# The thought stage of an eight-core decoder kernel: last token by a product, first gate in the cross tail, centred state, turns behind the means

## The chip, the cores and the metric

The kernel runs on 8 cores of one Trainium2 chip. Each core works on 2 of the 16 samples, with no exchange between cores. The metric is the time of one execution in microseconds (us), that of the slowest core. A core has TensorE (PE in the profile; its weight loads are PEld), VectorE (DVE), ScalarE (ACT), GpSimd (POOL) and SyncE (SP, which here issues all DMAs).

## The reference, cut to what matters

A decoder of two layers on x (16 samples, 128 tokens, 512 features), each sublayer followed by a layer norm. The change touches the feed-forward of the first layer, the end of the sublayer ahead of it and the start of the one behind it:

```python
x = _layernorm(x + _L0_xattn_ref(...))                 # cross attention, eps 1e-5
# _L0_ffn_ref(x), D = 512, H = 2048, K_STEPS = 4, eps 1e-6
x_norm = layer_norm(x, in_gamma, in_beta)
thought = x_norm[:, -1, :] @ agg_w + agg_b
for _ in range(K_STEPS):
    t = layer_norm(thought, pn_gamma, pn_beta)
    t = jax.nn.gelu(t @ d1_w + d1_b, approximate=False)
    thought = thought + (t @ d2_w + d2_b)
broadcast = (thought @ bc_w + bc_b)[:, None, :]
gate = jax.nn.sigmoid(x @ gate_w + gate_b)
out = layer_norm(x + gate * broadcast, out_gamma, out_beta)
x = _layernorm(x + out)
# then the attention of the second layer, a WKV recurrence, and a feed-forward
# whose weights w1, w2 are made ternary, with a scale for each row
```

## The kernel before, in words

`build` (L1888) runs four programs one after the other, each a block of its own: an engine begins the next block when all engines have ended the one before. They are the first attention, `layer0_cross_attention` (L500), `thought` (L833) and `second_layer` (L1351). Within a block each engine has a queue in program order and waits on semaphores.

The cross attention walks over 16 double steps p from -2 to 19. The last ones are a tail: TensorE weighs the last values (L648) at p = 16 and 17, and projects the last outputs, y6 and y7 (L611), at 16 and 18. ScalarE copies between the two (L701), VectorE adds the result to x2 (L763), takes the statistics (L768 to L770), GpSimd makes 1/sqrt of the variance (L89 and L91, in a helper), VectorE normalises (L774). SyncE has loaded the thought stage's weights d1, d2, agg and gate there already.

The thought stage holds the state of the core's two samples as eight columns (four chunks of 128 features, two samples). Its parts in order:
- TensorE turns x2 for both samples (L1045), ScalarE copies it to xT (L1151), VectorE takes the last tokens out (L1279). `first_norm` (L1216): mean by a product with a matrix of 1/512 (L1049), centring, square, variance (L1052), GpSimd's power, scaling, gamma and beta.
- `square` (L1004) multiplies by agg. ScalarE copies the result to `parts` with a sum of each row (`keep_parts`, L1125); `sum_parts` (L996) adds the groups and turns them; `pick_sums` (L1234) and L1065 give the mean.
- Four steps l. `centre` (L1239): state, mean, centred state, its square, the scaled token tT. TensorE: variance product (L1070), the up product with d1 (L1080, 64 records in the trace), turns of h (L1089), the down product with d2 (L1101). ScalarE copies h (L1158) and does the Gelu (L1161). VectorE's `activations` (L1264) apply 1/deviation and bias before the Gelu. The variance goes through GpSimd.
- In between, as work that fills gaps, a quarter k = l-1 of w1 and w2 is made ternary in each step. ScalarE sums absolute values (`sum1` L1137, `sum2` L1144), VectorE makes scales (`scale` L1173) and rounds (`round1` L1184, `round2` L1189), GpSimd narrows to bf16 (`narrow`, L985), TensorE turns (`turn_ternary` L1030, "before" or "behind" the down product), VectorE clips to -1..1 (`keep_ternary` L1193). SyncE loads the rows at the stage's start (`rows`, L947), the first 1 MB of w1 first. In ScalarE's queue `sum1(0, ...)` stands ahead of `keep_parts(0)` (L1152, L1153).
- The gate product x2 @ gate is cut into 16 pieces (`gate`, L1015), spread over the waits up to l = 2; VectorE adds its bias (`gated`, L1211).
- At the end: last state (L1311), `square` with bc, two row products that spread it over 128 tokens (L1121), and VectorE's half = 0.5 bcb + row (L1321).

The second layer starts with ScalarE's tanh on the gates (L1609), VectorE's product and sum with x2 (L1747, L1749), statistics, and GpSimd's x2 + out_beta (L1696); then the normalisations (L1754, L1757, L1762), the turn of x3 and the query product (L1491). Its weights are issued by SyncE at its start (L1461). `ORDER` (L1330) fixes in which order the two samples take turns on each engine.

Of the kernel before, what the change touches and what calls it, by code (L numbers as in the profile page):

```python
# [6 lines left out]
F32 = mybir.dt.float32  # L7
# [16 lines left out]
class Bank:  # L24
# [23 lines left out]
    def read(self, b, use):  # L48
        return b * self.drains + self.after[use] + START

# [449 lines left out]
def layer0_cross_attention(nc, dram, x1, x2, cross, cross_in, d1, d1_in, d2, d2_in, early, early_in, W, second_in, ident):  # L500
# [6 lines left out]
    with ExitStack() as ctx:  # L507
# [18 lines left out]
        rs = sb("rs2", [128, B])  # L526

# [31 lines left out]
        xs = [[Bank(ctx, nc, f"xs{i}{e}", [(f"s{t}", 1) for t in range(i, STEPS, 2)]) for e in range(2)] for i in range(2)]  # L559
# [10 lines left out]
        n2_rstd = Steps(ctx, nc, "norm2_gpsimd", "eps rstd")  # L570
# [25 lines left out]
        def _(pe):  # L596
# [54 lines left out]

            pe.wait_ge(cross_in, 5 * 16)
            for p in range(FIRST, LAST):
# [13 lines left out]
                if 0 <= p - 2 < DOUBLES:  # L667
                    u, half = divmod(p - 2, 2)
                    weigh(u, 2 * half)
                    weigh(u, 2 * half + 1)  # L670

        @block.scalar
        def _(act):
# [29 lines left out]
            for p in range(FIRST, LAST):  # L703
                ahead = 0 <= p + 1 < DOUBLES
                now = 0 <= p < DOUBLES
                if p >= 4 and p % 2 == 0 and (p - 4) // 2 < UNITS:
                    output((p - 4) // 2)
                if ahead:
# [17 lines left out]
        def _(dve):  # L726
# [51 lines left out]
            for p in range(FIRST, LAST):  # L778
# [25 lines left out]
                for b in last_add(p):  # L804
                    moments(b)

        @block.gpsimd
        def _(pool):
            pool.memset(power[:], -0.5).then_inc(made, 1)
            pool.wait_ge(made, 1)  # L810
            for p in range(FIRST, LAST):
# [6 lines left out]
                for b in last_add(p):  # L818
                    reciprocal_deviation(pool, n2.sem, n2.at(b, "moments"), n2_rstd, b, st[:, b, 7:8], rs[:, b:b + 1],
                                         power[:, 0:1], 1e-5, tick)  # L820

# [11 lines left out]
def thought(nc, dram, W, x2, xT, half, ident, identb, d1, d2, d1_in, d2_in, early, early_in, second_in):  # L833
# [6 lines left out]
    with ExitStack() as ctx:  # L840
# [19 lines left out]
        base = sb("base", [128, NC * B])  # L860
        xc = sb("xc", [128, NC * B])
        xn = sb("xn", [128, NC * B])
        sq = sb("sq", [128, NC * B])
        mu = sb("mu", [128, B])
# [3 lines left out]
        base_mean = sb("base_mean", [128, B])  # L868
# [18 lines left out]
        def bank(name):  # L887
            return ctx.enter_context(nc.psum_tensor(name, [128, 512], F32))

        stats_b, turn0, turn1, up0, up1, part0, part1, tw = (bank(n) for n in  # L890
                                                             "stats turned0 turned1 up0 up1 part0 part1 tw".split())
# [3 lines left out]
        turned, up, part = (turn0, turn1), (up0, up1), (part0, part1)  # L895

# [7 lines left out]
        first = Steps(ctx, nc, "first_vector", "th mu xc sq var xn xg t")  # L904
        chain = Steps(ctx, nc, "thought_vector", "picked0 picked1 th mu xc sq t var z0 z1")
        kept = Steps(ctx, nc, "thought_bases", "base base_mean")
        fixed_ready, bias_ready = sem("fixed_means"), sem("up_bias")
        deviation = Steps(ctx, nc, "thought_gpsimd", "eps rstd")
        mean_full, var_full, fixed_full, sum_full, row_full = (sem(n + "_filled") for n in "mean var fixed_mean sum row".split())
# [1080 lines left out]
```

## Time and profile before

| | |
|---|---|
| time, median of the shown runs | 468.93 us (467.28 to 488.41) |
| the profiled execution's own time | 470.1 us |
| its span, slowest core | 468.1 us (cores: 462.7 to 468.1) |
| busy in the span | PE 82%, PEld 51%, DVE 54%, ACT 39%, POOL 21% |
| mean granted TensorE clock | 0.91 of full speed |

Times in the rows count from the start of the slowest core's span. A row of the timeline gives start, duration, engine, line, operation, output<-input with shapes, how many instructions were merged, and in brackets the idle time of the engine ahead of it and what ended it.

### The profile page before, as it was taken

The page shows a single profiled execution, that of the slowest core. Times are in us where ns is not written, and L with a number is a line of the kernel's source. Part 1 is how long each engine was busy: PE and PEld are TensorE (multiplying, and loading weights), DVE is VectorE, ACT ScalarE, POOL GpSimd, SP SyncE. Part 2 cuts the span into 40 slices and gives each one's busy share as a digit, 9 for nine tenths or more (in the row PEclk, how much of TensorE's full clock was granted, in tenths as well). Part 3 has the DMA queues.
Part 4 walks back from the last instruction along what each step waited for, and adds up shares of the span by engine and source line. Part 5 has one row for each costly group of instructions (what it writes and reads, how often), then busy time and mean ns, then how long its engine had stood idle before and what let it go on. Part 6 is the DMA issues. An engine that isn't in the chain of part 4 may idle for free. (4 is left out here: it accounts for less than half of the span.)

```text
span 468.1 us, 6701 instructions; the slowest of 8 cores (462.7 to 468.1 us)
## 1 busy us (share of the span) xinstructions
PE 383.4 (82%) x2428; PEld 238.1 (51%) x2428; DVE 252.2 (54%) x557; ACT 184.8 (39%) x500; POOL 98.6 (21%) x176
## 2 busy tenths in 40 slices
PE   5989999998799999999975899998269797256554
PEld 5667767764244444445342666665159473254122
DVE  0135343433486675667541247764834743899763
ACT  2324322230276555656541463531221830902361
POOL 1101211111044424243421043331540001010001
PEclk9899999999899999999998799988759887578788
DMA  7997000000599500000000993500560000000001
GB/s 191 251 291 270 2 1 0 0 1 1 170 306 321 218 1 1 0 1 0 1 1 6 302 304 93 189 30 28 188 216 1 1 1 0 0 2 0 0 1 45
DMA packets 9463, 40.21 MB, mean 86 GB/s; under 512 B 1988, under 2 KB 3160, under 8 KB 6872
## 3 DMA queue, kind: packets, MB, share of 16 engines
q1 hardware_dynamic: 8600, 39.63, 27.2%
q8 instruction: 20, 0.33, 0.3%
q10 hardware_dynamic: 832, 0.17, 0.2%
q14 instruction: 11, 0.09, 0.1%
HBM read 39.26 MB, written 0.53 MB: 85 GB/s over the span
## 5 line engine op out<-in xcount | busy, mean ns | idle before, releaser
L817 POOL TENSOR_SCALAR px<-px,xinv 128x512 f32<-128x512 f32 x64 | 43.1, 691 | 75.4 <-DVE xinv L738 75.4
L683 ACT ACTIVATE px<-xs,xmax 128x512 f32<-128x512 f32 x64 | 43.7, 687 | 32.0 <-DVE xmax L733 32.0
L733 DVE TENSOR_REDUCE xmax<-xs 128x1 f32<-128x512 f32 x64 | 41.0, 683 | 26.9 <-PE xs L625 26.9
L633 PEld LDWEIGHTS xt<-identf,px 128*128 128x128 f32 x256 | 28.5, 141 | 21.4 <-issue 19.4
L633 PE MATMUL xt<-identf,px 128*128 128x128 f32 x256 | 34.2, 275 | 3.8 <-ACT pT L677 3.4
L625 PE MATMUL xs<-kx,qx 64*128 64x512 f32 x128 | 31.8, 615 | 0.7 <-ACT qx L693 0.7
L648 PE MATMUL xo<-pT,vx 128*64 128x512 f32 x128 | 30.8, 604 | 0.9 <-DVE x L763 0.9
L397 ACT ACTIVATE pa<-pa,amax 128x128 f32<-128x128 f32 x32 | 12.4, 390 | 45.9 <-DVE amax L466 45.9
L300 PE MATMUL y<-wo,oaT 128*128 128x512 f32 x64 | 29.0, 596 | 0.8 <-DVE oaT L474 0.8
L89 POOL TENSOR_SCALAR rstd<-moments 128x1 f32<-128x1 f32 x10 | 3.6, 364 | 117.5 <-DVE moments L1731 117.5
L493 POOL TENSOR_SCALAR pa<-pa,ainv 128x128 f32<-128x128 f32 x32 | 11.3, 372 | 74.9 <-DVE ainv L470 74.9
L743 DVE COPY pT<-xt 128x512 f32<-128x512 f32 x32 | 22.1, 690 | 8.8 <-PE xt L633 8.2
L625 PEld LDWEIGHTS xs<-kx,qx 64*128 64x128 f32 x128 | 11.0, 186 | 19.9 <-issue 19.0
L677 ACT ACTIVATE pT<-xt 128x512 f32<-128x512 f32 x32 | 19.1, 596 | 3.6 <-PE xt L633 3.6
L985 POOL TENSOR_SCALAR wb<-w_rows 128x2048 bf16<-128x2048 f32 x8 | 15.2, 1897 | 18.1 <-DVE w_rows L1186 9.8
L474 DVE COPY oaT<-ot 128x512 f32<-128x512 f32 x8 | 5.5, 691 | 23.6 <-PE ot L288 23.6
L1621 ACT ACTIVATE p_h<-p_h,pmax 128x128 f32<-128x128 f32 x32 | 12.3, 387 | 14.6 <-DVE pmax L1776 14.6
L300 PEld LDWEIGHTS y<-wo,oaT 128*128 128x128 f32 x64 | 11.5, 190 | 12.6 <-issue 11.5
L1080 PE MATMUL up<-d,tT 128*32 128x256 f32 x256 | 16.3, 412 | 0.0
L648 PEld LDWEIGHTS xo<-pT,vx 128*64 128x64 f32 x128 | 8.0, 136 | 15.9 <-issue 15.6
L419 DVE COPY kT<-pr 128x512 f32<-128x512 f32 x8 | 5.5, 691 | 18.3 <-PE pr L245 18.3
L240 PE MATMUL pr<-latT,wq 96*128 96x256 f32 x64 | 14.5, 380 | 0.4 <-issue 0.4
(319 smaller groups left out, 798.2 us busy)
## 6 DMA issues: line engine op xcount, KB each, us to landing
d<-dram_d_in SPq DMA_DIRECT2D x2, 4096.0 KB, 28.9
w_rows<-dram_w_in SPq DMA_DIRECT2D x8, 1024.0 KB, 6.3
wo<-dram_wo_in SPq DMA_DIRECT2D x1, 3072.0 KB, 27.4
wo<-dram_wo_in SPq DMA_DIRECT2D x2, 1024.0 KB, 16.7
rows<-dram_rows_in SPq DMA_DIRECT2D x1, 1280.0 KB, 25.9
early_square<-dram_agg_in SPq DMA_DIRECT2D x1, 1024.0 KB, 7.0
gate<-dram_gate_in SPq DMA_DIRECT2D x1, 1024.0 KB, 21.8
early_square<-dram_bc_in SPq DMA_DIRECT2D x1, 1024.0 KB, 11.2
```

What stands on the lines that cost most here:

```text
L240: mm = pe.matmul(bank.t[:, j * B * T:(j + 1) * B * T], wq[:, c, n:n + DN], latT[:, c].rearrange("p b t -> p (b t)"), start=(c == 0), stop= ...
L300: mm = pe.matmul(y[b].t[:], oaT[:, b, h, :], wo[:, h, :], start=(h == 0), stop=(h == H0 - 1))
L625: pe.matmul(bank.t[:], q[own(e), u % 2, i * 128:(i + 1) * 128], k[own(e), u % 2, :], start=True, stop=True)\
L633: mm = pe.transpose(xt[e].t[:, m * 128:(m + 1) * 128], px[:, t % 4, e, m * 128:(m + 1) * 128], ident[:])
L648: mm = pe.matmul(xo.t[own(e), :], v[:, b, m, n:n + DX], pT[:, u % 2, e, m, :], start=(m == 0), stop=(m == 3))
L677: act.activation(pT[:, u % 2, 0, :, i * 128:(i + 1) * 128], xt[0].t[:].rearrange("p (m q) -> p m q", m=4), ACT.Copy)\
L683: act.activation(px[:, t % 4, e, :], bank.t[:], ACT.Exp, bias=xmax[:, t % 4, e:e + 1], accum_out=xsum[:, t % 4, e:e + 1]).then_inc(bank.dr ...
L733: dve.tensor_reduce(xmax[:, t % 4, e:e + 1], bank.t[:], X, ALU.max, negate=True).then_inc(x_max[e], 1)
L743: dve.tensor_copy(pT[:, u % 2, 1, :, i * 128:(i + 1) * 128], xt[1].t[:].rearrange("p (m q) -> p m q", m=4))\
L817: pool.tensor_scalar(tile, tile, xinv[:, t % 4, e:e + 1], 1.0, ALU.mult, ALU.mult).then_inc(x_norm[e], 1)
L985: pool.tensor_scalar(out[:], rows[k % 2][:], -MAGIC, 1.0, ALU.add, ALU.mult).then_inc(low, 1)
L1080: mm = pe.matmul(up[i][n * PAD:(n + 1) * PAD, 0:HALF], tT[:, c, :], d1[:, c, n * D + i * HALF:n * D + (i + 1) * HALF], start=(c == 0), sto ...
```

## The change

- The last token of each sample is picked by a product of x2 with a column of the identity that GpSimd has scaled by a second 1/deviation; the column comes from the variance of the cross norm. The first norm in the thought stage is then only gamma and beta. The first sample's pick, its turn (copied by ScalarE to x1) and its gate product (16 records, into a bank `gate_bank` kept open across the blocks) move into the cross stage's tail.
- `centre` works on a state whose constant part is centred already (`centred_base`, `fixed`), so the mean is subtracted straight from the product's bank; the variance product moves between the two halves of up.
- `sum_parts` and the means are cut in halves; the ternary turns "behind" move from behind the down product to behind the means, the scales' turn between the halves of the sum; the last ternary turns go to the very end, and ScalarE clips them by Sign.
- The second sample's gate is eight pieces, one, two, one and four of them. ScalarE loads Gelu's table at the start and does tanh on a gate in steps 2 and 3; VectorE mixes by steps (`spare`): (tanh + 1) times bcb/2 plus x2 in steps 2 and 3, x2 + out_beta in step 4, the rest behind the row products.
- The second layer starts with the statistics.

The diff, cut:

```diff
 (cross stage, TensorE)
+            def first_sample():
+                token, turned = xs[0][0], xs[0][1]
...
+                for c in range(NC):
+                    mm = pe.transpose(turned.t[:, c * 128:(c + 1) * 128], x2[:, 0, c * 128:(c + 1) * 128], ident[:])
+                mm.then_inc(turned.filled, 1)
...
+                for c in range(NC):
+                    mm = pe.matmul(token.t[:, c:c + 1], x2[:, 0, c * 128:(c + 1) * 128], last["column"][:, 0:1], start=True, stop=True)
...
+            def first_gate():
...
+                for i in range(2):
+                    for c in range(NC):
+                        pe.matmul(gate_bank[:, i * 256:(i + 1) * 256], x1[:, 0, c * 128:(c + 1) * 128],
+                                  W["gate"][:, c, i * 256:(i + 1) * 256], start=(c == 0), stop=(c == NC - 1))
...
+                if p - 2 == DOUBLES - 1:
+                    first_sample()
+            first_gate()
 (cross stage, GpSimd: second_deviation after each reciprocal_deviation: variance, eps2, pow, last)
 (thought stage, TensorE)
+            for c in range(NC):
+                mm = pe.matmul(stats[:, c:c + 1], x2[:, 1, c * 128:(c + 1) * 128], last["column"][:, 1:2], start=True, stop=True)
+            mm.then_inc(fixed_full, 1)
...
             for l in range(1, K_STEPS + 1):
-                sum_parts(l - 1)
...
+                sum_half(l - 1, 0)
+                if l > 1:
+                    turn_scales(l - 2)
+                sum_half(l - 1, 1)
...
+                mean_half(l, 0)
+                mean_half(l, 1)
+                if l == 1:
                     gate(2)
-                pe.wait_ge(chain.sem, chain.at(l - 1, "sq"))
-                pe.matmul(stats[:, NC * B:2 * NC * B], mean_of[:], sq[:], start=True, stop=True).then_inc(var_full, 1)
...
+                else:
+                    turn_ternary(l - 1, "behind")
...
+                    if i == 0:
+                        pe.wait_ge(chain.sem, chain.at(l - 1, "sq"))
+                        pe.matmul(stats[:, NC * B:2 * NC * B], mean_of[:], sq[:], start=True, stop=True).then_inc(var_full, 1)
+                turn_h(l, 0)
                 if l == 1:
+                    gate(1)
+                turn_h(l, 1)
+                if l == 1:
+                    gate(4)
 (VectorE, centre)
+                dve.tensor_tensor(by_chunk(xc[:]), by_chunk(shifted[:]), per_token(means), ALU.subtract).then_inc(*chain.did("xc"))
...
+                if l > 1:
+                    keep_ternary(l - 1, "behind")
+                dve.wait_ge(var_full, l)
...
+            def mix_bias(b):
+                dve.wait_ge(gate_done, b + 1)
+                dve.scalar_tensor_tensor(half[:, b, :], W["tg"][:, b, :], 1.0, bcb[:], ALU.add, ALU.mult).then_inc(mixing, 1)
+                dve.wait_ge(mixing, 2 * b + 1)
+                dve.tensor_tensor(half[:, b, :], half[:, b, :], x2[:, b, :], ALU.add).then_inc(mixing, 1)
...
                 keep_ternary(l, "before")
                 round2(k)
+                spare(l)
 (second layer, VectorE)
                 yield "mix"
-                dve.wait_ge(scalar_did.sem, scalar_did.at(0, "tanh"))
-                dve.scalar_tensor_tensor(r, tg[:, b, :], 1.0, hb[:, b, :], ALU.add, ALU.mult).then_inc(*mine.did("gsum"))
-                after("gsum")
-                dve.tensor_tensor(r, r, x2[:, b, :], ALU.add).then_inc(*mine.did("mixed"))
-                after("mixed")
-                moments(r, "")
+                moments(mix[:, b, :], "")
```

## Rows read from the trace of the kernel before

**Rows 1.** Timeline, tail of the cross stage and first operation of the thought stage.
```profile
245.56 3.65 PE L648 MATMUL xo<-pT,vx 128*64 128x512 f32 x16 [0.87 <-DVE x L763]
...
250.00 1.10 PE L611 MATMUL xo<-oT,wox 128*128 128x512 f32 x2 [0.78 <-ACT oT L701]
...
253.34 0.55 POOL L91 TENSOR_TENSOR rs<-rs,power_x 128x1 f32<-128x1 f32 x1
...
254.79 1.94 PE L1045 MATMUL up<-identf,x 128*128 128x128 f32 x8 [3.70 <-PEq L507]
```

**Rows 2.** Timeline, start of the last stage.
```profile
329.41 1.15 ACT L1609 ACTIVATE tg<-tg 128x512 f32<-128x512 f32 x2 [3.06 <-PEq L840]
...
330.04 2.48 POOL L1696 TENSOR_TENSOR base<-x,rows 128x512 f32<-128x512 f32 x2
330.07 3.00 DVE L1747 SCALAR_TENSOR_TENSOR residual<-tg,half_broadcast 128x512 f32<-128x512 f32 x1 [0.94 <-ACT tg L1609]
...
337.13 0.72 DVE L1754 SCALAR_TENSOR_TENSOR residual<-residual,moments,rows 128x512 f32<-128x512 f32 x1
...
345.76 5.56 PE L1491 MATMUL bank<-x3T_uk,wq 128*128 128x128 f32 x32
```

**Rows 3.** Timeline, thought stage to the first down product.
```profile
261.55 0.63 ACT L1141 ACTIVATE gone<-w_rows 128x512 bf16<-128x512 f32 x1 [4.19 <-DMA w_rows<-dram_w_in]
...
264.88 1.54 PE L1024 MATMUL tw<-gate,x 128*128 128x256 f32 x6
...
265.07 0.20 ACT L1131 ACTIVATION_READ_ACCUMULATOR parts<-part 128x1 f32 x1
...
266.26 0.95 PE L1001 MATMUL turned<-pick,parts 128*128 128x2 f32 x8
...
269.16 3.66 PE L1080 MATMUL up<-d,tT 128*32 128x256 f32 x64
...
274.99 3.66 PE L1101 MATMUL part<-d,hT 128*32 128x256 f32 x64
```

**Rows 4.** Windows: stretch, length, busy PE PEld DVE ACT POOL (instructions), granted clock, DMA share, GB/s.
```profile
261.00:263.10 2.10, 2.10 (x6) 1.18 (x4) 0.50 (x5) 1.55 (x5) 0.00 (x0) 0.50 0.98 281
...
310.00:312.00 2.00, 2.00 (x24) 1.06 (x20) 1.90 (x7) 0.39 (x1) 0.00 (x0) 0.50 0.01 1
```

**Rows 5.** Timeline, step 3 and the up product of step 4.
```profile
295.80 3.66 PE L1080 MATMUL up<-d,tT 128*32 128x256 f32 x64
...
298.12 1.67 DVE L1186 TENSOR_SCALAR w_rows<-w_rows,winv 128x512 f32<-128x512 f32 x4
...
299.87 0.36 DVE L1274 SCALAR_TENSOR_TENSOR z<-turned,rstd,bias 128x8 f32<-128x8 f32 x2
...
301.23 3.66 PE L1101 MATMUL part<-d,hT 128*32 128x256 f32 x64
...
302.10 1.28 DVE L1190 TENSOR_SCALAR w_rows<-w_rows,winv 128x2048 f32<-128x2048 f32 x1
...
304.60 1.09 DVE L1237 TENSOR_SCALAR picked<-pick,row_sum 128x2 f32<-128x2 f32 x2 [1.23 <-ACT parts L1131]
...
307.27 0.16 DVE L1252 TENSOR_TENSOR mu<-stats,base_mean 128x2 f32<-128x2 f32 x1 [0.28 <-PE stats L1065]
...
308.20 5.35 PE L1080 MATMUL up<-d,tT 128*32 128x256 f32 x64
```

**Rows 6.** Timeline, narrowing and last rounding of step 2.
```profile
288.19 1.90 POOL L985 TENSOR_SCALAR wb<-w_rows 128x2048 bf16<-128x2048 f32 x1 [3.36 <-DVE w_rows L1186]
...
289.69 1.48 DVE L1190 TENSOR_SCALAR w_rows<-w_rows,winv 128x2048 f32<-128x2048 f32 x1
```

**Rows 7.** Timeline, last square product.
```profile
324.02 1.86 PE L1009 MATMUL part<-early_square,tT 128*32 128x256 f32 x16
```

**Rows 8.** DMA issues from 200 us on: KB each, us from issue to landing.
```profile
wq<-dram_wq_in SPq DMA_DIRECT2D x1, 1024.0 KB, 8.1
```

More of the change, by code:

```diff
@@ L830, with thought @@
 CONSTS = 7
-def thought(nc, dram, W, x2, xT, half, ident, identb, d1, d2, d1_in, d2_in, early, early_in, second_in):
+def thought(nc, dram, W, x2, last, xT, half, ident, identb, d1, d2, d1_in, d2_in, early, early_in, second_in, tw):
     with ExitStack() as ctx:
@@ L863, in thought @@
         sq = sb("sq", [128, NC * B])
-        mu = sb("mu", [128, B])
         var = sb("var", [128, B])
@@ L1242, in centre @@
                 if l == 1:
-                    dve.tensor_tensor(by_chunk(thT[:]), by_chunk(sums), per_feature(agg_b), ALU.add).then_inc(*chain.did("th"))
+                    dve.tensor_tensor(by_chunk(shifted[:]), by_chunk(sums), per_feature(fixed[:, 0, :]), ALU.add)\
+                        .then_inc(*chain.did("shifted"))
+                else:
+                    after(kept, l - 2, "centred")
+                    dve.tensor_tensor(shifted[:], sums, centred_base[:], ALU.add).then_inc(*chain.did("shifted"))
@@ L1244, in centre @@
+                if l == 1:
+                    dve.tensor_tensor(by_chunk(thT[:]), by_chunk(sums), per_feature(agg_b), ALU.add).then_inc(*kept.did("th"))
                 else:
                     after(kept, l - 2, "base")
-                    dve.tensor_tensor(thT[:], sums, base[:], ALU.add).then_inc(*chain.did("th"))
-                dve.wait_ge(mean_full, l + 1)
-                if l == 1:
-                    dve.tensor_scalar(mu[:], means, fixed_mean[:, 0:1], None, ALU.add).then_inc(*chain.did("mu"))
-                else:
-                    after(kept, l - 2, "base_mean")
-                    dve.tensor_tensor(mu[:], means, base_mean[:], ALU.add).then_inc(*chain.did("mu"))
@@ L1262, in centre @@
                     .then_inc(*chain.did("var"))
+                after(kept, l - 1, "th")
+                dve.tensor_tensor(by_chunk(base[:]), by_chunk(thT[:]), per_feature(d2_b), ALU.add).then_inc(*kept.did("base"))
             def activations(l, i):
@@ L1605, in sample @@
                 done, mine = vector[b], scalar[b]
-                yield "gate"
-                act.activation(tg[:, b, :], tg[:, b, :], ACT.Tanh, scale=0.5).then_inc(*mine.did("tanh"))
                 yield "mixed_norm"
```

307 lines of the change are left out of this document (173 added, 134 removed).

## The prediction

> **What bounds the kernel now.** I read the spans and granted clocks of the cores first, then the timeline of the slowest core around the changed stage, then the granted clock of short stretches. The span is 468.1 us on the slowest core and the execution took 470.1; the shown runs have a median of 468.93, so the profiled execution stands 1.2 us above it. I make the sum on the profiled one and take its difference off the median. The thought stage starts at 254.75, just ahead of its first transposes [rows 1], and ends at 329.4, where the last stage's tanh stands [rows 2]: 74.6 us. No engine is full in it. It is one dependent chain: a product of a matrix with two tokens (64 records, 3.66 us), a copy, a turn, a few operations on eight columns, the next product [rows 3]. A removed operation is worth something only where it ends last. TensorE runs at 2.4 GHz (granted 1.00) while it is busy and falls to 1.2 (0.50) after it has stood idle: behind 3.7 us of idling its transposes at 254.79 took 1.94 [rows 1], and at 263 it was still at 0.50 [rows 4]. At 308.20 the same 64 records took 5.35 us, through another stretch at 0.50 [rows 4, 5]. A change that empties TensorE can pay for it there.
>
> **A, the tail of the cross stage.** Between the last weighing (ends 249.2) and the last output product at 250.00, which waited for ScalarE's copy [rows 1], TensorE now does four transposes and four one-column products. The transposes cost 0.5 us at the high clock, half of what they would at the low one (1.94 for eight, so 0.97 for four); the products with their 8 weight loads 0.95, as the sum at 266.26 [rows 3]; the change of tile shape I put at 0.4, from the gap between up (last record issued at 299.0) and the turn behind it, which lets VectorE start at 299.87 [rows 5]. The output product and its chain come 1.0 us later. Behind it stand 16 records of the gate at 0.26 (six took 1.54 [rows 3]), from 252.1 to 256.3. GpSimd adds four small operations, one a power of 0.55 [rows 1], to its old last one: about 1.4 us, to 256.3 too. The block ends when both do. The thought stage starts at 256.6: +1.85 (1.2 to 2.8; at the low clock the gate alone would add 4).
>
> **B, from there to the end of the first product of 64 records.** The first norm loses two means, a variance and a power, and the gate leaves the way of the agg product, which can start 2.1 us into the stage. But its result passes through ScalarE's copies, and ahead of these in ScalarE's queue stand four sums over the first 1 MB of w1. They waited for the load until 261.55, 6.8 us into the stage, and took 2.6; the copies came right behind, the second one's sum being read at 265.07 [rows 3]. Nothing in the diff moves the load or the sums. So the copies stay 9.5 us into the stage, and the shorter norm is hidden by a load. What is won lies behind the copies: no gate ahead of the sums (266.26, a microsecond after the copy), no gate operation ahead of the picks, one step less on VectorE between mean and product. The product would start 12.55 us in instead of 14.4 (269.16) and, with the variance inside it (loads and the two changes of tile shape, 0.75), end at 16.95 instead of 18.1: -1.1 at the high clock. But TensorE, which the gate kept busy, now idles from 4.2 to 10 us into the stage, longer than the 3.7 us of [rows 1], and five us of gate did not bring the high clock back before 263 [rows 4]. At the low clock the sums, means and two gate pieces cost 2.4 us more, and the product 1.7 if it is caught for as long as at 308.20. Bounds -1.1 and +5. I take +1.9, near the middle.
>
> **C, to the second product.** Five gate pieces stand before the down product where three stood: it starts 2.8 us behind the end of the up product, before 2.2 (274.99 less 272.8 [rows 3]). From its start to the second up product it was 8.4 us, as three gate pieces (1.5) and two more (1.1) stood in the way; now about 6.0. In sum -1.8 (-2.4 to -1.0).
>
> **D, steps 2 and 3.** Before, a step lasts 12.40 us (295.80 to 308.20): activations at +4.07, down at +5.43, mean at hand at +11.5 (307.27), next up [rows 5]. After it, the ternary turns go behind the means into the old gap, and half of the sums ahead of them: the mean is at hand 5.35 us behind the down product instead of 6.0, the next up 6.15 behind it instead of 6.97. But the variance inside up costs TensorE 0.75, and VectorE's queue now waits for it at up +2.65: only then come the scales (0.9) and four roundings (1.67 [rows 5]), so the activations start at +5.45 and the down product at +6.15. Gain and loss cancel: 12.3. And VectorE gets a mixing step behind its last rounding, two operations of 0.7 with two SBUF inputs each. What such an operation does beside GpSimd the rows show: one that takes 0.7 took 3.00, until GpSimd's two additions (2.48) were over [rows 2], and a rounding of 1.28 [rows 5] took 1.48 when it began within GpSimd's narrowing of 1.90 [rows 6]. That narrowing is released by the last rounding. It will be waiting when the first mixing operation ends, and the second one then waits until it is over, 3.1 us behind the rounding; the picks, queued behind, wanted to start 1.2 us behind it (302.10 + 1.28 to 304.60 [rows 5]). The second pick is 1.6 us late, and the mean with it, of which the turns take back 0.4: 13.55 a step, +2.3 for both. Bounds -0.3 (no blocking) and +4.
>
> The Trainium skill (SBUF — State Buffer, "Who interferes with whom") says of the ports that VectorE shares with GpSimd: "Issue order, not op shape, decides who blocks." By that rule the narrowing, once in, stops the second mixing operation fully; without it D would be -0.2. The trace agrees: 3.00 us at 330.07, behind an addition that began at 330.04.
>
> **E, from the fourth up product to the last square product.** Before 15.8 us (308.20 to 324.02 [rows 5, 7]), 1.7 of it low clock, as the last ternary turns stood ahead of the square product. Now it follows the last addition at once. That addition waits for two bias additions in VectorE's queue, of which GpSimd holds the second as above: 12.2 us, with half of a low stretch 13.0. -2.8 (-3.9 to -1.9).
>
> **F, from the square product to the end of the stage.** Before 5.35 (324.02 to 329.4 [rows 2, 7]). Now two turns come first, and the row products are done at 3.35 and 4.3; VectorE does four operations of 0.7 instead of two, to 6.5. The last ternary turns and ScalarE's two Sign copies of 1024 columns, which I put at 1.1 each (0.63 for 512 at 261.55 [rows 3], and no more than double), go to 7.1. End at 7.35: +2.0 (1.0 to 3.3).
>
> **G, the last stage.** Gone are the tanh, 3.00 + 0.7 for the first sample's product and sum, 0.6 + 0.7 for the second's, and GpSimd's additions that stretched the first [rows 2]. The statistics start at once; the first centring comes 2.1 us into the stage, before 7.75 (337.13): -5.6. Late next would be the query product, at 10.7 us instead of 16.4 (345.76); its weights are issued 0.9 us in and land 8.1 later [rows 8], at 9.0, so the gain is whole. Bounds -5.8 and -4.7 (a load 2.6 us later).
>
> **Sum**: 1.85 + 1.9 - 1.8 + 2.3 - 2.8 + 2.0 - 5.6 = -2.15 us. 470.1 becomes 467.95; from the median of 468.93, 466.8.
>
> **The rivals.** *No blocking*: mixing and narrowing run side by side. For it: no row shows an operation with two SBUF inputs beside GpSimd's narrowing, and the rounding at 289.69 lost only 0.2 us [rows 6]; against it [rows 2]. D becomes -0.2 and E 0.9 less: 463.4. *High clock or early load*: for it, TensorE is busy until 4.2 us into the stage; against it [rows 1, 4]. B becomes -1.1: 463.8 (a first load that lands 2 us earlier gives 464.8). *Both, and F no dearer than +1.0*: 459.4 or less. On the other side *the low clock decides*: TensorE waits longer at the load, and in each step for VectorE, so the first product falls wholly into the low clock (+1.6 more) and those of steps 2 and 3 are caught too, 1.7 each. The sum becomes +2.85: 471.8. It decides once the low clock costs 2.15 us more than I put in; for it [rows 4], against it that the products of steps 2 and 3 ran at the high clock. That the change does less than it says, the shortened norm behind a load, is in the forecast.
>
> **How the numbers follow.** Forecast 0.42; no blocking 0.18; high clock or early load 0.14; both 0.09; low clock decides 0.17. A measurement of this kernel tells about 2%, 9.4 us, from no change, so only the case of both reaches faster; with some room for a term I got wrong 0.12. Slower by 2% is above 478.3, beyond what the low clock gives: 0.03. Within: 0.85. Range: from below the case of both to above that of the low clock, 458 to 473.
>
> **What would show it.** A thought stage that starts near 256.6; ScalarE's first copy still 9.5 us into it, behind the four sums; a granted clock of 0.50 before the first up product; VectorE idle at the variance and its activations 5.4 us behind up; a second mixing operation of some 2 us, not 0.7; the first centring 2 us into the last stage. Wrong would be a first copy 6 us in (then B is worth -4), mixing operations all of 0.7, or a query product that waits for its load.

## The result, and the profile after

The changed kernel takes 464.79 us (median of 4 runs, 462.95 to 465.68), the kernel before 468.71 beside it. The ratio on record is 0.9891, 95% interval 0.9859 to 0.9924; the two medians as they stand give 0.9916. The forecast was 466.8 with a range of 458 to 473. The gain is 0.8 to 1.1%, within what was called no change, and real by its interval. The profiled execution took 465.32 us. Some executions, of both kernels and of the experiments below, ran with TensorE of some cores slowed in the cross stage, so whole times are compared only between executions without it, and otherwise the text compares lengths inside the thought stage, mainly on cores that were not slowed.

The spans of the cores, after:

```profile
core 0: 463.3 us, clock 0.909
...
core 3: 458.5 us, clock 0.923
core 4: 455.5 us, clock 0.918
...
core 7: 455.0 us, clock 0.918
```

Before they lay between 462.7 and 468.1. Cores 2, 4 and 7 gained more than core 0, and the slowest core alone counts.

The timeline of core 0 after, tail of the cross stage (this answers [rows 1]):

```profile
248.96 1.10 PE L622 MATMUL xo<-oT,wox 128*128 128x512 f32 x2
249.90 3.62 PE L685 MATMUL gate_bank<-gate,x 128*128 128x256 f32 x16
...
252.90 0.55 DVE L816 TENSOR_SCALAR x<-x,st,rs 128x512 f32<-128x512 f32 x1 [1.01 <-POOL rs L98]
252.97 0.60 POOL L858 TENSOR_SCALAR again<-st,rs 128x1 f32<-128x1 f32 x1
...
254.58 0.26 POOL L864 TENSOR_SCALAR last_token<-identf,again 128x1 f32<-128x1 f32 x1
...
255.15 0.20 POOL L1034 MEMSET mean_of<- 128x128 f32 x1 [0.31 <-POOLq L515]
```

The gate product ends at 253.52, GpSimd's last operation at 254.84, and the thought stage starts 0.3 behind the later of the two: GpSimd sets it. The first of GpSimd's four added operations took 0.60 on all eight cores. A `tensor_scalar` of the same shape took 0.19 in this chain (at 253.66), so most likely it waited for VectorE's normalisation, which began 0.07 earlier and ended at 253.45.

The same core, from the first load to the first up product (answers [rows 3]):

```profile
261.87 0.63 ACT L1218 ACTIVATE gone<-w_rows 128x512 bf16<-128x512 f32 x1 [4.06 <-DMA w_rows<-dram_w_in]
...
264.33 0.36 ACT L1208 ACTIVATE parts<-part 128x256 f32<-128x256 f32 x1
...
264.93 1.84 PE L1060 MATMUL turned<-pick,parts 128*128 128x2 f32 x8 [4.80 <-ACT parts L1208]
...
269.47 3.64 PE L1163 MATMUL up<-d,tT 128*32 128x256 f32 x32
...
273.40 1.93 PE L1163 MATMUL up<-d,tT 128*32 128x256 f32 x32
```

ScalarE still waits for w1 until 6.7 us into the stage and copies at 9.2. TensorE sat idle for 4.8 us ahead of the sums, which then took 1.84 where they took 0.95 [rows 3]; the first half of the up product took 3.64 and the second 1.93. The windows after of core 0 show the level (columns as in [rows 4]): 1.2 GHz in the first, 2.4 in the second, and both in the third.

```profile
269.50:273.10 3.60, 3.60 (x34) 1.42 (x33) 0.00 (x0) 0.00 (x0) 0.00 (x0) 0.50 0.99 330
273.10:286.00 12.90, 12.90 (x175) 8.62 (x173) 10.66 (x32) 7.02 (x19) 4.71 (x4) 1.00 0.60 220
...
296.80:302.60 5.80, 5.80 (x69) 2.89 (x68) 2.88 (x13) 0.38 (x1) 1.05 (x2) 0.71 0.39 161
```

Step 2 of core 0 and the up product of step 3 (answers [rows 5, 6]):

```profile
284.17 1.93 PE L1163 MATMUL up<-d,tT 128*32 128x256 f32 x32
...
286.46 0.17 DVE L1350 TENSOR_REDUCE var<-stats 128x2 f32<-128x8 f32 x1 [1.18 <-PE stats L1169]
...
289.01 0.62 DVE L1365 SCALAR_TENSOR_TENSOR z<-turned,rstd,bias 128x8 f32<-128x8 f32 x4
...
290.05 3.66 PE L1183 MATMUL part<-d,hT 128*32 128x256 f32 x64
...
292.19 0.67 DVE L1371 SCALAR_TENSOR_TENSOR half_broadcast<-tg,bcb 128x512 f32<-128x512 f32 x1
292.46 2.16 POOL L1047 TENSOR_SCALAR wb<-w_rows 128x2048 bf16<-128x2048 f32 x1 [1.27 <-DVE w_rows L1274]
292.90 2.26 DVE L1373 TENSOR_TENSOR half_broadcast<-half_broadcast,x 128x512 f32<-128x512 f32 x1
...
295.08 0.34 DVE L1322 TENSOR_SCALAR picked<-pick,row_sum 128x2 f32<-128x2 f32 x2
...
296.80 3.45 PE L1163 MATMUL up<-d,tT 128*32 128x256 f32 x32
```

The wait for the variance and the blocked second mixing operation are both there: 2.26 us instead of 0.67 for the first. GpSimd's narrowing stretched from 1.90 to 2.16 as well, since it was released while the first mixing operation ran.

ScalarE's last copy of the thought stage, and the first centring and the query product of the last one, which starts at 330.31 (answers [rows 2]):

```profile
329.06 1.02 ACT L1249 ACTIVATE w2q<-up 128x1024 bf16<-128x1024 bf16 x1
...
332.44 0.72 DVE L1847 SCALAR_TENSOR_TENSOR residual<-half_broadcast,moments,rows 128x512 f32<-128x512 f32 x1
...
341.07 1.27 PE L1595 MATMUL bank<-x3T_uk,wq 128*128 128x128 f32 x5
```

The stage by its terms, all from starts and ends of such rows; the thought stage of before lasts 74.6 us on core 3, of after 75.2 on core 0:

| term | forecast | measured (core 0 after less core 3 before) |
|---|---|---|
| A, last weighing to start of thought | +1.85 | 5.53 to 7.41: +1.9 |
| B, start to end of first up | +1.9 | 18.08 to 20.20: +2.1 |
| C, to second up | -1.8 | 10.58 to 8.84: -1.7 |
| D, steps 2 and 3 | +2.3 | 24.80 to 27.19: +2.4 |
| E, fourth up to last square | -2.8 | 15.82 to 12.45: -3.4 |
| F, last square to stage end | +2.0 | 5.35 to 6.50: +1.15 |
| G, stage end to query product | -5.6 | 16.39 to 10.76: -5.6 |
| sum | -2.15 | -3.2 |

The slowest core's span fell by 4.8 (468.1 to 463.3): 3.2 from the terms, and 1.5 because its cross stage ran 1.5 ahead in this execution (the last weighing ends at 247.7 instead of 249.2). The medians differ by 3.9. The other cores tell more, but only of the thought stage: from the start of the query product to the end it was 122.2 us on core 0 and 118.4 on core 3, so the spans above differ through that part too. Before, the thought stage lasted 74.2 to 74.9 on all eight. After, 74.1 to 75.5 on cores 0, 1, 3, 5 and 6, where ScalarE's wait for w1 ended 5.6 to 7.5 us into the stage, and 71.0 to 71.4 on cores 2, 4 and 7 (4.9 to 5.4). The copy comes 2.46 behind the end of that wait on every core, so a late load moves everything behind it. The low clock adds to that: on those three cores the up product of step 4 takes 4.12, on the others 5.0 to 5.6. On core 1, whose wait ended only 0.2 later than core 2's, the stage is 2.7 longer, nearly all of it low clock. On the late cores 0, 3, 5 and 6 the wait ended 1.4 to 2.2 later than core 2's, and the stage is 3.6 to 4.1 longer. The mean of the eight stages fell from 74.7 to 73.6.

### The profile page after: what moved, and what is told of

It is laid out like the page before. It is cut to its first block and busy times, and to the rows that moved or that the text cites. A ratio compares the mean times of both kernels' runs of the same rounds, so it can differ in the third digit from the quotient of the medians.

```text
span 463.3 us, 6738 instructions; the slowest of 8 cores (455.0 to 463.3 us)
## 1 busy us (share of the span) xinstructions
PE 386.6 (83%) x2438; PEld 239.6 (52%) x2440; DVE 254.6 (55%) x557; ACT 186.6 (40%) x503; POOL 98.8 (21%) x180
## 5 line engine op out<-in xcount | busy, mean ns | idle before, releaser
L775 DVE TENSOR_REDUCE xmax<-xs 128x1 f32<-128x512 f32 x48 | 30.2, 683 | 26.9 <-PE xs L636 26.9
L722 ACT ACTIVATE px<-xs,xmax 128x512 f32<-128x512 f32 x48 | 32.7, 685 | 27.3 <-DVE xmax L775 27.3
L500 POOL TENSOR_SCALAR pa<-pa,ainv 128x128 f32<-128x128 f32 x32 | 11.3, 372 | 74.9 <-DVE ainv L477 74.9
L1163 PE MATMUL up<-d,tT 128*32 128x256 f32 x256 | 20.0, 467 | 0.0
L636 PE MATMUL gate_bank<-kx,qx 64*128 64x512 f32 x32 | 16.3, 589 | 0.0
```

The source lines that it names most:

```text
L636: pe.matmul(bank.t[:], q[own(e), u % 2, i * 128:(i + 1) * 128], k[own(e), u % 2, :], start=True, stop=True)\
L722: act.activation(px[:, t % 4, e, :], bank.t[:], ACT.Exp, bias=xmax[:, t % 4, e:e + 1], accum_out=xsum[:, t % 4, e:e + 1]).then_inc(bank.dr ...
L775: dve.tensor_reduce(xmax[:, t % 4, e:e + 1], bank.t[:], X, ALU.max, negate=True).then_inc(x_max[e], 1)
L1163: mm = pe.matmul(up[i][n * PAD:(n + 1) * PAD, 0:HALF], tT[:, c, :], d1[:, c, n * D + i * HALF:n * D + (i + 1) * HALF], start=(c == 0), sto ...
```

## The experiments

All are built on the changed kernel, except the eighth. "Stage" is the length of the thought stage; "step" is from one up product's start to the next.

**Mixing ahead of the rounding.** Theory: the order in VectorE's queue sets the block, so a mixing step placed ahead of the rounding is over when the narrowing is released.

```diff
                 keep_ternary(l, "before")
+                if l > 1:
+                    spare(l)
                 round2(k)
-                spare(l)
+                if l == 1:
+                    spare(l)
```

> The changed kernel, but in steps 2, 3 and 4 VectorE does its extra pair (mixing, and the two additions of out_beta) ahead of its last rounding instead of behind it. In the changed kernel the pair took 0.67 + 2.26 us beside GpSimd's narrowing, which the last rounding releases. My theory (the narrowing blocks the second operation, and the picks queue behind it): the pair now takes 0.7 to 0.9 + 0.7, the picks of steps 2 and 3 start when their sums are ready, 0.9 us earlier each, the last addition 0.8 earlier; the stretch from the thought stage's start to its end falls by 2.4 us (1.8 to 3.0) on every core, the time from 464.8 to about 462.4. Rival (the picks are late through the amount of VectorE's work, not through a blocked port): the rounding now stands where the pair stood, the stretch keeps its length within 0.4 us.

Both mixing operations ran free (0.81 and 0.69 us), and the step gained nothing: the rival's number came true, though not for its reason. The timeline of core 1 of this kernel, step 2:

```profile
290.72 1.90 POOL L1047 TENSOR_SCALAR wb<-w_rows 128x2048 bf16<-128x2048 f32 x1 [2.66 <-DVE w_rows L1274]
...
291.16 1.48 DVE L1322 TENSOR_SCALAR picked<-pick,row_sum 128x2 f32<-128x2 f32 x1 [0.49 <-ACT parts L1208]
```

An operation on two columns, 0.23 us elsewhere, took 1.48 and ended with the narrowing. The way from the down product to the next up was 6.99 us at its best and 7.67 on core 1, against 6.75 at its best after; stages 71.2 to 75.6. I had expected 2.4 us: missed. The block is not the mixing operation's; here it fell on the next operation that VectorE started beside the narrowing. That suggests a cure on GpSimd's side, which the fifth experiment tries.

**The copies ahead of the four sums.** Theory: the load of w1 hides the shortened norm (B). Rival: something else keeps the copies late.

```diff
-            sum1(0, range(4))
             keep_parts(0)
+            sum1(0, range(4))
```

> The changed kernel with two lines of ScalarE's queue exchanged: the copies of the agg product stand ahead of the four sums over w1's first rows, which wait for their load. My theory (the shortened first norm is hidden behind that load): the first copy starts 3 to 4 us into the thought stage instead of 7.4 to 10.0, and the stage shortens by 5 us (3 to 6; not the whole, as ScalarE still does the sums over w2 ahead of its copies of h, and VectorE waits for bcb's load before its picks in step 1); time 460. Rival (what holds the first up product is the low clock of TensorE and the work around it, not the queue): the copy moves, but the stage shortens by less than 1 us.

Timeline of core 0 of this kernel, whose stage starts at 254.9:

```profile
257.80 0.38 ACT L1208 ACTIVATE parts<-part 128x256 f32<-128x256 f32 x1 [0.50 <-PE part L1094]
...
262.08 1.93 PE L1163 MATMUL up<-d,tT 128*32 128x256 f32 x32
262.12 0.63 ACT L1218 ACTIVATE gone<-w_rows 128x512 bf16<-128x512 f32 x1 [2.99 <-DMA w_rows<-dram_w_in]
...
266.01 1.91 ACT L1224 ACTIVATE gone<-w_rows 128x2048 bf16<-128x2048 f32 x1 [1.33 <-DMA w_rows<-dram_w_in]
...
267.92 0.64 ACT L1238 ACTIVATE h<-up 128x256 f32<-128x256 f32 x2
```

The copy comes 2.9 us into the stage instead of 9.2, the first up product 7.2 in instead of 14.3 (5.8 to 9.5 on cores 0 to 5). Stages: 67.4 to 68.6 on cores 0 to 3, 71.9 on core 4 and 69.8 on core 5. Which core's load is late changes from one execution to the next, so like is compared with like. Where ScalarE's wait for w1 ended 7.0 to 7.2 us into the stage (cores 0, 3, 4), the mean is 69.5, after 75.3 on its late cores; where it ended at 5.0 to 5.7 (cores 1, 2, 5), the mean is 68.4, after 72.0 on cores 1, 2, 4 and 7. So the load did hide what the change saves in the norm, worth about 4 to 6 us. The last two lines show what is late next: ScalarE waits for w2's load and copies h only behind that sum, 1.7 us after the up product is done (266.2). On cores 0, 2, 4 and 5 the way from the first down product to the second up grew from 6.15 to between 7.7 and 10.0, since VectorE waits in its first mixing step for the load of bcb.

The clock did not follow the wait alone. On cores 1, 3 and 4 TensorE went from the gate piece to the sums without a wait, and still stood at the low clock; core 1 of this kernel:

```profile
259.06 1.71 PE L1060 MATMUL turned<-pick,parts 128*128 128x2 f32 x8
```

The first up product took 5.2 us on these three, and 4.11 on cores 0, 2 and 5.

**TensorE kept busy in the wait for the load.** Eight products whose result nobody reads, behind the first gate pieces.

```diff
             gate(1)
+            for _ in range(8):
+                pe.matmul(turn1[:, 0:HALF], xT[:, 1, 0:128], W["gate"][:, 0, of_half(0)], start=True, stop=True)
```

> The changed kernel with 8 more gate-sized products on TensorE (16 records, result unused), right behind the first gate piece of the thought stage, where TensorE otherwise waits 5 us for ScalarE's copies. My theory (the idle stretch costs the high clock at the first up product): granted clock 1.00 there; from the first copy to the end of the first up product 7.5 to 8 us instead of 10.5, the stage 2.5 to 3 us shorter on the cores whose load comes late, 1 to 2 shorter on the others. Rival (the low clock there doesn't come from the idling): the clock stays at 0.50 and the stage keeps its length or grows by up to 1 us.

Timeline of core 3 of this kernel (the eight products are 16 records):

```profile
257.74 3.62 PE L1141 MATMUL turned<-gate,x 128*128 128x256 f32 x16
261.19 0.95 PE L1060 MATMUL turned<-pick,parts 128*128 128x2 f32 x8
...
263.49 1.93 PE L1165 MATMUL up<-d,tT 128*32 128x256 f32 x32
```

The sums took 0.95 again and each half of the first up product 1.93. Its end came 14.7 us into the stage on cores 3 and 6 (early load) and 16.5 to 16.8 on cores 2 and 7 (late load). The stages are 68.1 with the early load, after 71.0 to 71.4 on cores 2, 4 and 7, and 68.3 to 68.5 with the late one, after 75.0 to 75.5. On these four cores work in place of the idling brought the first up product to the high clock, as the theory said. The sixth experiment shows that it does not do so on every core, and the second showed the low clock without a wait right ahead, so what TensorE did before this wait counts too. The gain was larger than the theory's, because the up product of step 3 ran at the high clock as well, though the gap ahead of it was the same 6.75. That of step 4 fell on cores 3 and 6 (5.7) and not on 2 and 7.

**A short gate product in the tail.** Two of its eight pieces are left; the first sample's gate is then made from one chunk of features in four.

```diff
-                    for c in range(NC):
-                        pe.matmul(gate_bank[...], x1[:, 0, c * 128:(c + 1) * 128], W["gate"][:, c, ...], ...)
+                    pe.matmul(gate_bank[...], x1[:, 0, 0:128], W["gate"][:, 0, ...], start=True, stop=True)
```

> The changed kernel with the gate product in the cross tail cut to 2 of its 8 pieces (the first sample's gate is then made from one chunk of features only). My theory, from the trace after: GpSimd's second deviation sets the end of the cross stage (its last operation ended at 254.84, the gate's at 253.5, the next block began at 255.1), so from the end of the last weighing to the thought stage's start stays at 7.4 us within 0.1 and the time within noise. Rival (the gate sets it): 1 us or more shorter.

From the last weighing to the start of the thought stage: 7.42 us, as with the whole gate. Timeline of core 3 of this kernel:

```profile
248.38 1.03 PE L684 MATMUL gate_bank<-gate,x 128*128 128x256 f32 x4
...
253.06 0.27 POOL L863 TENSOR_SCALAR last_token<-identf,again 128x1 f32<-128x1 f32 x1
...
253.64 0.20 POOL L1033 MEMSET mean_of<- 128x128 f32 x1 [0.31 <-POOLq L515]
```

TensorE is done 4.2 us before the stage starts, so the gate product is no part of A. Of A's 1.9 us, 1.4 come from GpSimd's four small operations: before, the block ended behind VectorE's normalisation, 0.6 us after GpSimd's power, and now it ends behind these four, 2.0 us after it. The other 0.5 is the turns and picks that TensorE does ahead of the last output product, which now starts 1.24 behind the last weighing instead of 0.78 [rows 1].

**The narrowing moved to the next step.** GpSimd's second narrowing of each step waits until the next step's state is centred, and so runs beside the next up product.

```diff
+                if l > 1:
+                    pool.wait_ge(kept.sem, kept.at(l - 1, "centred"))
+                    narrow(l - 2, 1)
                 reciprocal_deviation(pool, ...)
                 narrow(l - 1, 0)
-                narrow(l - 1, 1)
+            pool.wait_ge(last_ready, 1)
+            narrow(K_STEPS - 1, 1)
```

> The changed kernel, but GpSimd's second narrowing of a step (that of the w2 rows) is done in the next step, once VectorE has made the centred base, and the last one behind the last state. In the run with the mixing ahead of the rounding the blocked operation was no longer the mixing but the second pick (1.48 us for two columns), so the block had moved, not gone: from the down product to the next up product 6.99 us at the high clock, 6.75 in the changed kernel. My theory (the narrowing blocks whatever VectorE does with the shared ports behind its last rounding): now neither is blocked, pair 0.7 + 0.7, picks 0.2 or so; from down to the next up product of steps 2 and 3 6.15 us, as in step 1, and from the last down product to the square product 5.0 instead of 5.24. At the high clock the stage is 1.4 us shorter than in the changed kernel. Rival (6.75 is set by something else, as ScalarE's copies): it stays at 6.75.

461.99 us, ratio 0.9846 to the kernel before (0.9802 to 0.9889). Timeline of core 0 of this kernel, step 2:

```profile
291.22 1.35 DVE L1278 TENSOR_SCALAR w_rows<-w_rows,winv 128x2048 f32<-128x2048 f32 x1
292.49 0.67 DVE L1375 SCALAR_TENSOR_TENSOR half_broadcast<-tg,bcb 128x512 f32<-128x512 f32 x1
293.20 0.69 DVE L1377 TENSOR_TENSOR half_broadcast<-half_broadcast,x 128x512 f32<-128x512 f32 x1
...
296.43 1.90 POOL L1047 TENSOR_SCALAR wb<-w_rows 128x2048 bf16<-128x2048 f32 x1 [4.94 <-DVE thT L1350]
```

Down to next up: 6.15 on all cores, after 6.75 at its best. Steps 2 and 3 last 12.03 each. The 24 up products of steps 2 to 4 on the eight cores all took 4.11 us; after, those of step 3 took 5.2 to 5.8 on every core and those of step 4 5.0 to 5.6 on five. The stage of core 0 falls from 75.2 to 70.8. Of these 4.35 us the block itself accounts for 1.4 (0.60 in each of two steps, 0.2 in the last); the rest is low clock that went with it.

**The same with TensorE kept busy.**

> The same, and with the 8 filling products that kept TensorE at the high clock before the first up product (cores with a high clock throughout had a stage of 68.1 to 68.5 us). Both theories add: the stage lasts 66.7 to 67.2 us on cores that stay high, 8 us less than the changed kernel's slow cores, and the time of an undisturbed execution is 457 to 459 us. Rival (the low clock comes back wherever the filling ends, since TensorE's idle time only moves): two low stretches of 1.7 us each show up in steps 2 to 4 and the stage is 70 us or more.

459.85 us, ratio 0.9795 (0.9767 to 0.9823); expected were 457 to 459. The stage fell to 65.2 to 66.8 on cores 0, 2, 5, 6 and 7, and to 68.4 to 71.0 on cores 1, 3 and 4. Only on cores 0, 2 and 6 did the first up product take 4.11; on the other five it took 5.0 to 6.0. Core 1 of this kernel waited just 1.45 us ahead of the sums:

```profile
264.90 1.02 PE L1064 MATMUL turned<-pick,parts 128*128 128x2 f32 x8 [1.45 <-ACT parts L1214]
...
268.02 2.81 PE L1169 MATMUL up<-d,tT 128*32 128x256 f32 x32
```

The two gains add where the first product is fast; filling does not keep the clock up on every core: partly confirmed.

**Narrowing late, copies first, bcb's halving in step 2.** The three waits found so far together, without filler.

```diff
-                    dve.wait_ge(bcb_in, 16)
-                    dve.tensor_scalar(bcb[:], bcb[:], 0.5, None, ALU.mult).then_inc(tables, 1)
-                    dve.wait_ge(tables, 4)
                 elif l < 4:
+                    if l == 2:
+                        dve.wait_ge(bcb_in, 16)
+                        dve.tensor_scalar(bcb[:], bcb[:], 0.5, None, ALU.mult).then_inc(tables, 1)
+                        dve.wait_ge(tables, 4)
```

> The changed kernel with the late narrowing, with ScalarE's copies of the agg product ahead of the sums over w1, and with the halving of bcb, which waits for its load, moved from step 1 to step 2. With the copies alone ahead, the stage lasted 67.4 to 71.9 us, and on some cores 7.7 to 10 us passed from the first down product to the second up product instead of 6.15, in which VectorE's queue stood at bcb's load. My theory: 6.15 there on every core, the stage 65.5 to 68.5 us, and a time of 456 to 459. Rival (what stood there was w1's second load or the low clock): 7.7 or more stays.

454.58 us (453.31 to 456.44), ratio 0.9693 (0.9658 to 0.9728): 3.1% less than before, while the change alone is 1.1%. Stages are 61.2 to 61.8 on cores 1, 2, 4 and 7, and 65.0 to 67.5 on the other four, and from the first down product to the second up it is 6.15 to 6.5 on all. Timeline of core 0 of this kernel, which has 67.5:

```profile
262.67 1.93 PE L1167 MATMUL up<-d,tT 128*32 128x256 f32 x32
...
265.99 1.91 ACT L1228 ACTIVATE gone<-w_rows 128x2048 bf16<-128x2048 f32 x1 [1.62 <-DMA w_rows<-dram_w_in]
267.90 0.64 ACT L1242 ACTIVATE h<-up 128x256 f32<-128x256 f32 x2
...
273.63 4.02 PE L1187 MATMUL part<-d,hT 128*32 128x256 f32 x64
```

The up product ends at 264.6, ScalarE's copy of h waits until 267.9 for w2's load and its sum, and the down product starts 13.15 behind the up product's start instead of 6.8 on cores 1 and 2. Core 3 lost its 3.4 us in another way, by low clock: the sums took 1.71 (0.95 at the high clock), the four gate pieces behind them 2.05 (1.11), and the first half of up 3.01 (1.93).

**The kernel before, with GpSimd's addition behind its first deviation.** This asks whether the 3.00 us product of [rows 2], on which D and G rest, was the same lock.

```diff
                 yield "gate"
-                pool.tensor_tensor(base[b][:], x2[:, b, :], ob, ALU.add).then_inc(*mine.did("x2b"))
                 yield "mix"
                 deviation("f", 1e-6)
+                pool.tensor_tensor(base[b][:], x2[:, b, :], ob, ALU.add).then_inc(*mine.did("x2b"))
```

> The kernel before, with one thing changed in the last stage: GpSimd's two additions x2 + out_beta come behind its first deviation of each sample, no longer first. My theory (the addition held VectorE's first mixing product, 3.00 us instead of 0.7, through the ports that they share): the product takes 0.7, the query product starts 14.1 to 15.4 us into the last stage instead of 16.4 (1 to 2.3 us of the 5.6 that the change won there), as the additions may now hold a later operation of VectorE for up to 1.2 us. Rival (3.00 is how long a first operation of a block takes): it stays at 3.00 and 16.4.

467.08 us, ratio 0.9948 (0.9927 to 0.9968). Timeline of core 6, the start of the last stage:

```profile
328.87 0.69 DVE L1746 SCALAR_TENSOR_TENSOR residual<-tg,half_broadcast 128x512 f32<-128x512 f32 x1 [0.94 <-ACT tg L1609]
...
333.03 1.26 POOL L1697 TENSOR_TENSOR base<-x,rows 128x512 f32<-128x512 f32 x1
...
333.62 1.22 DVE L1753 SCALAR_TENSOR_TENSOR residual<-residual,moments,rows 128x512 f32<-128x512 f32 x1
```

The product takes 0.69 instead of 3.00; the query product comes 15.1 us into the last stage instead of 16.4. Of 2.3 us won, 1.0 is given back, half of it at the centring, which took 1.22 instead of 0.72 beside the moved addition. The block is confirmed, and again it moves with GpSimd's operation.

This run has the thought stage of the kernel before, unchanged, and shows one thing more: on cores 0 and 1 the up product of step 3 took 5.3 us, behind a gap of 6.98 and 7.01, where it had taken 3.66 on all eight cores of the profile before.

The Trainium skill (SBUF — State Buffer, "Who interferes with whom") calls this pair of ports an exclusive lock, shared by two-input operations and by some one-input ones of VectorE. The traces here agree: blocked were an operation with two inputs (2.26 us) and one with a single input of two columns (1.48 us).

**The first step of the seventh freed of w2's load.** Copies of h and Gelu ahead of w2's sum; activations ahead of scales and roundings, in step 1.

```diff
-                sum2(l - 1)
+                if l > 1:
+                    sum2(l - 1)
...
+                if l == 1:
+                    sum2(0)
...
+                if l == 1:
+                    activations(l, 0)
+                    activations(l, 1)
                 scale(k)
                 round1(k)
```

> The run with late narrowing, copies first and bcb's halving in step 2, and one thing more: in step 1 ScalarE copies h and does the Gelu ahead of the sum over w2's rows, and VectorE does its activations ahead of the scales and roundings. In that run the cores split: where w2's load came early, from the first up product to the first down product 6.8 us and a stage of 61.2 to 61.9; where it landed 11.3 us into the stage, ScalarE and VectorE stood at it, 10.6 to 13.2 us and a stage of 65.0 to 67.5. My theory (that load, not the clock, makes the late cores late): 6.8 us from first up to first down on every core whose up product runs at the high clock, 8.0 at the low one, all stages 61 to 64 us, and as the slowest core decides, 2 to 3 us off its 454.6: 452. Rival (the work only moves behind the down product and holds the picks): the stage of the late cores stays at 65 us or more.

No gain over the seventh: stages of 65.4 to 68.8 on cores 2, 3, 6 and 7 and up to 69.3 on the others, where the seventh had 61.2 to 67.5; the shortest execution took 454.64 us, and the seventh's median is 454.58. The step's way to the down product is short (2.68 behind the up product's end), but from there to the second up it was 8.4 to 9.1 instead of 6.15: w2's sum, the scales and the roundings now stand ahead of the picks. Steps 2 lasted 12.9 to 13.7 with up products of 4.9 to 5.8. The rival was right that the work only moves; I had expected a gain.

**The fifth with the variance product ahead of up again.**

```diff
+                pe.wait_ge(chain.sem, chain.at(l - 1, "sq"))
+                pe.matmul(stats[:, NC * B:2 * NC * B], mean_of[:], sq[:], start=True, stop=True).then_inc(var_full, 1)
                 for i in range(2):
...
-                    if i == 0:
-                        pe.wait_ge(chain.sem, chain.at(l - 1, "sq"))
-                        pe.matmul(stats[:, NC * B:2 * NC * B], mean_of[:], sq[:], start=True, stop=True).then_inc(var_full, 1)
```

> The run with late narrowing alone (461.99), with the variance product back ahead of the up product, as in the kernel before. My account: inside up it costs TensorE 0.45 us a step (up 4.11 instead of 3.66 us) and holds VectorE, but saves the 0.3 us in which it stood between the centring and up; as nothing else holds the picks now, from up to down 5.43 us instead of 5.88 and from down to the next up 6.45 to 6.5 instead of 6.15: a step of 11.9 instead of 12.03, the stage 0.1 to 0.5 us shorter, no difference in the time that can be measured. Rival (the move inside up is worth what it is meant to be, the wait for the variance off the path): a step of 12.3 or more.

Steps of 11.76 us on all cores, against 12.03: up starts 0.18 later (6.33 behind down), takes 3.66 instead of 4.11, and its down product follows at 5.43 instead of 5.88. The last part, up 4 to the square product, is 10.45 instead of 10.91. Putting the variance inside up costs 0.28 us a step and 0.46 in the last: a part of the change that loses. It has not been run together with the seventh.

## Why the prediction was right, and where not

The time came out 2.0 us below the forecast and inside the range. No rival came whole: mixing was blocked, the first product's first half ran at the low clock, and the sum stayed negative. One piece of *the low clock decides* did come, the product of step 3.

- **A** measured +1.9 against +1.85, for half of the reason given and with two errors that cancel. I put the ends of the gate product and of GpSimd's chain both 7.1 behind the last weighing; they came 5.8 and 7.1 behind it. The fourth experiment shows that the gate could be cut at no gain. In GpSimd's chain I had 1.0 for the later start and 1.4 for the four operations; they were 0.5 and 2.0.
- **B** measured +2.1 against +1.9. The copies stayed behind the sums and the load, as argued (second experiment). From the copy to the end of up it was 7.1 us with filler (third) and 10.2 to 11.1 without, so the low clock cost 3.1 to 4.0 where I had taken 3.0. The +1.9 was the middle of bounds of which the upper, +5, was not worked out: the costs named for the low clock bring B to +3.0. The forecast treated the load as if it landed alike everywhere; it varies by 2.6 us between cores, and the changed kernel passes that on.
- **C** measured -1.7 against -1.8.
- **D** has the right sum from two errors that cancel. The step at the high clock is 12.63, not 13.55: VectorE has the variance 2.30 behind up instead of 2.65 and begins the activations at 4.84 instead of 5.45, and the picks came 0.9 us late instead of 1.6, so that the block costs 0.60 a step where I had 1.25. The variance inside the up product costs TensorE 0.45 (4.11 against 3.66), where I had 0.75. But two steps took 27.2, because the up product of step 3 fell to the low clock. The forecast had given that to the rival alone, with the argument that these products ran at the high clock before. The step that failed is this argument. Even in the stage of before the product of step 3 can fall, as cores 0 and 1 of the eighth experiment show. The fifth experiment shows what stands in its place: with the narrowing moved none falls, nor in the sixth, seventh and tenth, which move it too (96 products of steps 2 to 4 in the four runs). In the ninth, which moves it too, those of step 2 fell, behind gaps of 8.4 to 9.1. How the block brings it about is not settled. A gap of 6.97 between down and up left the clock up in the profile before and one of 6.75 did not on core 0 of this kernel, while 6.75 did after the filler, and on cores 0 and 4 of the second experiment without it; so it isn't the gap's length alone.
- **E** was mis-sized: -3.4 (cores without a low stretch -4.7) against -2.8. The block, put at 0.9 here, costs 0.2: from the last down product to the square product 5.24, and 5.03 without it (fifth experiment).
- **F** was mis-sized more: +1.15 against +2.0. The row products were done 3.0 and 3.85 us behind the square product, not 3.35 and 4.3, the last Sign copy took 1.02 and ended at 6.3, not 7.1, and the stage's end followed 0.25 later.
- **G** was right to 0.1 us.

So of the 3.2 us on the slowest core, 5.6 come from the last stage and 3.4 from the end of the thought stage. C gives 1.7 more. Back go 1.9 in the cross stage's tail (1.4 of it GpSimd's chain), 2.1 in B and 2.4 in D, most of both low clock, and 1.2 in F. What the shorter norm should have brought lies behind a load: it needed one line moved in ScalarE's queue to become some 4 to 6 us.

## What to carry to other kernels

A chain that was made shorter still ends at whatever stands ahead of it in the next engine's queue: look for the load waits in that queue, and move the dependent operation ahead of them in the same change. Where VectorE is blocked by a GpSimd operation, try to move GpSimd's; reordering VectorE's own queue handed the block to the next operation here. Price a stall on TensorE with the clock behind it: here 1.4 us of blocking brought 3 us of low clock.

## What the runs showed of the hardware that was not expected

- A one-input operation of 0.23 us on two columns took 1.48 beside GpSimd's narrowing of 1.90 (first experiment); in the ninth two small operations of 0.47 together took 1.51. It goes the other way too: in the tail of the cross stage an operation of GpSimd on one column took 0.60 beside VectorE's normalisation of 0.55, and one of the same form took 0.19 right behind.
- A GpSimd operation that is waiting gets in between two VectorE operations that are 0.04 us apart: in step 2 of core 0 the first mixing operation ends at 292.86, the second starts at 292.90, and takes 2.26 while the narrowing ends at 294.62.
- The clock of a product is not settled by the instructions just ahead of it. The up product of step 3 took 4.11 on cores 2, 3, 6 and 7 of the kernel with filler, nearly 30 us behind that filler, and 5.2 to 5.8 on all cores of the changed kernel, the instructions between being the same; but it took 4.11 without filler too, on cores 0 and 4 of the second experiment.
- The same 1 MB load was there for ScalarE 4.9 to 7.5 us into the stage, by core, and which cores are late changes between executions.
